# Expert row regions without a fill, padded behind the last row of each expert; one stored payload per token instead of two

## The edit

`x_rows` is no longer filled. Each region gets one more block of 256 rows (`STRIDE`), and once the totals are known SyncE writes 256 pad rows behind the last row of each expert (`sp_pads`, after unit 8's load) and one spare block early (`sp_spare`). `xr` holds one payload per token: the 8 scatters of the first choice go out, GpSimd waits until they have landed, rewrites token numbers and weights, and sends the 8 of the second. The copy of the payload (`pool_second`) goes. Mixture a stages its weights in 4 buffers, was 2, and its totals have a bank of their own, so that the last logits need not wait for the first table.

```diff
-ROWS = R * N + 8 * UW
+STRIDE = REGION + 1
+ROWS = (R * STRIDE + 1) * UW
...
-        self.stages = 4 if shared else 2
+        self.stages = 4
...
-        self.xr = [sb(f"xr{k}", [P, n, BT, 2, RW], F16) for k, n in enumerate((1, NB2 - 1))]
+        self.xr = [sb(f"xr{k}", [P, n, BT, RW], F16) for k, n in enumerate((1, NB2 - 1))]
...
+    def sp_pads(self, sp):
+
+        nc = self.core.nc
+        after(sp, self.s_tab, 2)
+        for e in range(R):
+            row = nc.values_load_multi_w_load_instructions(self.padded[0:1, e:e + 1], ...)[1][0]
+            rows = self.x_rows[bass.ds(row, UW), :].rearrange("(p t) f -> p t f", t=UT)
+            sp.dma_start(rows, self.core.pad[:, :, :].bitcast(WORD)).then_inc(self.s_pads.sem, 16)
+
+    def sp_units(self, sp):
+
+        for u in range(UNITS):
+            self.sp_unit(sp, u)
+            if u == XR:
+                self.sp_pads(sp)
...
-    def pool_second(self, pool, i):
-
-        after(pool, self.s_xl, 2 * i + 2)
-        rows = self.xr_of(i)
-        self.core.G.link(self.core.nc.gpsimd.tensor_copy(rows[:, :, 1, 0:2 * P], rows[:, :, 0, 0:2 * P]))
-
-    def pool_scatter(self, pool, i, j):
...
+    def pool_scatter(self, pool, i):
+
+        nc, G = self.core.nc, self.core.G
+        self.pool_ids(i, 0)
+        after(pool, self.s_slot, i + 1)
+        after(pool, self.s_pay, i + 1)
+        after(pool, self.s_xl, 2 * i + 2)
         for k in range(2):
...
+            if k:
+                after(pool, self.s_in[i], BT * 16)
+                self.pool_ids(i, 1)
+                G.link(nc.gpsimd.tensor_copy(self.xr_of(i)[:, :, 2 * P + 2:2 * P + 4].bitcast(F32).squeeze(2), self.second[:, i % 2, :]))
+            for j in range(BT):
+                nc.gpsimd.indirect_dma_start(self.x_rows, bass.IndirectOffsetOnAxis(self.slot[:, i, k, j:j + 1], 0),
+                                             self.xr_of(i)[:, j, :].bitcast(WORD), None).then_inc(self.s_in[i].sem, 16)
...
-        if i == NB2 - 1:
-            after(pe, self.s_tab, 1)
...
         after(dve, self.s_tanh, i + 1)
+        if i >= 2:
+            after(dve, self.s_in[i - 2], 2 * BT * 16)
...
-                    if kg in FILLED and q == 2:
-                        fill(FILLED.index(kg))
-                    if NG * NQ <= n < NG * NQ + 12 and n % 3 == 1:
-                        fill(FILLS + (n - NG * NQ) // 3)
```

More of the change, by code:

```diff
@@ L54 @@
 REGION = N // UW
-ROWS = R * N + 8 * UW
-PADS = 4
-FILLS = 4
+STRIDE = REGION + 1
+ROWS = (R * STRIDE + 1) * UW
 RW = 2 * P + 4
-FT = ROWS // P // FILLS // PADS
 XR = 8
@@ L132, in __init__ @@
         self.G = Ticks(nc.gpsimd, self.sem("gpsimd_chain"))
-        self.s_filled = [self.sem(f"slots_filled{h}") for h in range(2)]
+        self.pad = self.sb(ctx, "pad", [P, UT, RW], F16)
+        self.s_pad = self.sem("pad_rows_ready")
         self.signals = {}
@@ L339, in __init__ @@
         self.best = sb("best", [P, 2, BT])
+        self.second = sb("second", [P, 2, BT])
+        self.padded = sb("padded", [P, R], WORD)
         self.pick = sb("pick", [P, BT])
@@ L373, in __init__ @@
                                   for k in range(2))
-        self.totals = route[:, 2 * BT * R:2 * BT * R + R]
+        self.totals = [banks[:, 1, 2, 2 * UW - R:2 * UW], route[:, 2 * BT * R:2 * BT * R + R]]
         E2, J2 = 2 * E, 2 * self.jobs
@@ L389, in __init__ @@
         self.s_in = [sem(f"batch_scattered{i}", 2 * BT * 16) for i in range(NB2)]
+        self.s_spare, self.s_pads = sem("spare_block_filled", 16), sem("pads_written", 16 * R)
         self.s_xg = [sem(f"unit_rows_loaded{r}", 16 * in_ring[r]) for r in range(XR)]
@@ L432, in sp_unit @@
             after(sp, self.s_tab, 2)
+            after(sp, self.s_pads, 16 * R)
+            after(sp, self.s_spare, 16)
         b = nc.values_load_multi_w_load_instructions(
-            self.blk[0:1, u:u + 1], engines=(mybir.EngineType.SP,), min_val=0, max_val=R * REGION,
+            self.blk[0:1, u:u + 1], engines=(mybir.EngineType.SP,), min_val=0, max_val=R * STRIDE,
             skip_runtime_bounds_check_because="the number of a block of rows, at most the last")[1][0]
@@ L439, in sp_unit, with sp_spare @@
         sp.dma_start(self.xg[:, r, :, :].bitcast(WORD), rows).then_inc(self.s_xg[r].sem, 16)
+    def sp_spare(self, sp):
+        rows = self.x_rows[R * STRIDE * UW:ROWS, :].rearrange("(p t) f -> p t f", t=UT)
+        sp.wait_ge(self.core.s_pad, 1)
+        sp.dma_start(rows, self.core.pad[:, :, :].bitcast(WORD)).then_inc(self.s_spare.sem, 16)
+    def sp_pads(self, sp):
+        nc = self.core.nc
+        after(sp, self.s_tab, 2)
+        for e in range(R):
+            row = nc.values_load_multi_w_load_instructions(
+                self.padded[0:1, e:e + 1], engines=(mybir.EngineType.SP,), min_val=0, max_val=R * STRIDE * UW - UW,
+                skip_runtime_bounds_check_because="the row after an expert's last, within its region")[1][0]
+            rows = self.x_rows[bass.ds(row, UW), :].rearrange("(p t) f -> p t f", t=UT)
[5 more added lines that the diff above has]
+                self.sp_pads(sp)
     def sp_got(self, sp, n, g):
@@ L459, in pool_constants @@
         for k in range(R):
-            nc.gpsimd.memset(self.region[:, k:k + 1], float(k * N))
+            nc.gpsimd.memset(self.region[:, k:k + 1], float(k * STRIDE * UW))
         G.tick(nc.gpsimd.memset(self.seen[:, 0, :], 0.0))
@@ L473, in pool_constants, with pool_ids @@
                                 pattern=[[0, 1]], channel_multiplier=1).then_inc(self.s_const.sem, 1)
-    def pool_ids(self, i):
-        ids = self.xr_of(i)[:, :, :, 2 * P:2 * P + 2].bitcast(WORD).squeeze(3)
-        self.core.G.link(self.core.nc.gpsimd.iota(ids, [[1, BT], [N, 2]], base=i * BT, channel_multiplier=NT))
+    def pool_ids(self, i, k):
+        ids = self.xr_of(i)[:, :, 2 * P:2 * P + 2].bitcast(WORD).squeeze(2)
+        self.core.G.link(self.core.nc.gpsimd.iota(ids, [[1, BT]], base=k * N + i * BT, channel_multiplier=NT))
     def pool_biases(self, pool):
@@ L488, in pool_biases @@
         nc.gpsimd.tensor_tensor(self.b2s[:, :, :], self.b2f[:, :, :], self.b2h[:, :, :], ALU.subtract).then_inc(self.s_bias.sem, 1)
-    def pool_second(self, pool, i):
-        after(pool, self.s_xl, 2 * i + 2)
-        rows = self.xr_of(i)
-        self.core.G.link(self.core.nc.gpsimd.tensor_copy(rows[:, :, 1, 0:2 * P], rows[:, :, 0, 0:2 * P]))
-    def pool_scatter(self, pool, i, j):
[L498 to L501, removed]
-            after(pool, self.s_xl, 2 * i + 2)
-        for k in range(2):
-            nc.gpsimd.indirect_dma_start(self.x_rows, bass.IndirectOffsetOnAxis(self.slot[:, i, k, j:j + 1], 0),
-                                         self.xr_of(i)[:, j, k, :].bitcast(WORD), None).then_inc(self.s_in[i].sem, 16)
+    def pool_scatter(self, pool, i):
[3 more added lines that the diff above has]
+        after(pool, self.s_pay, i + 1)
+        after(pool, self.s_xl, 2 * i + 2)
+        for k in range(2):
+            if k:
[5 more added lines that the diff above has]
+                                             self.xr_of(i)[:, j, :].bitcast(WORD), None).then_inc(self.s_in[i].sem, 16)
     def pool_y(self, pool, u):
@@ L562, in a_hi @@
         after(act, self.s_xs, 2 * i + a + 1)
-        self.core.nc.scalar.activation(self.xr_of(i)[:, a * TPG:(a + 1) * TPG, 0, 0:P], self.xs[:, a * TPG:(a + 1) * TPG, :],
+        self.core.nc.scalar.activation(self.xr_of(i)[:, a * TPG:(a + 1) * TPG, 0:P], self.xs[:, a * TPG:(a + 1) * TPG, :],
                                        ACT.Copy).then_inc(self.s_xh.sem, 1)
@@ L571, in v_lo @@
         after(dve, self.s_xh, n + 1)
-        nc.vector.tensor_tensor(rows[:, :, 0, P:2 * P], self.xs[:, a * TPG:(a + 1) * TPG, :], rows[:, :, 0, 0:P],
+        nc.vector.tensor_tensor(rows[:, :, P:2 * P], self.xs[:, a * TPG:(a + 1) * TPG, :], rows[:, :, 0:P],
                                 ALU.subtract).then_inc(self.s_xl.sem, 1)
@@ L585, in p_turn @@
                     mm = nc.tensor.transpose(self.rturn[a][:, h, t * P:(t + 1) * P],
-                                             self.xr_of(i)[:, a * TPG + t, 0, h * P:(h + 1) * P], self.core.id16[:, :])
+                                             self.xr_of(i)[:, a * TPG + t, h * P:(h + 1) * P], self.core.id16[:, :])
             mm.then_inc(self.s_rt.sem, 1)
@@ L672, in v_place @@
         half = 0.5 / (SC * HS)
-        wt = self.xr_of(i)[:, :, :, 2 * P + 2:2 * P + 4].bitcast(F32).squeeze(3)
+        wt = self.xr_of(i)[:, :, 2 * P + 2:2 * P + 4].bitcast(F32).squeeze(2)
         after(dve, self.s_rank, i + 1)
@@ L681, in v_place @@
         after(dve, self.s_tanh, i + 1)
-        V.tick(nc.vector.tensor_scalar(wt[:, :, 0], self.gap[:, 1, :], half, half, ALU.mult, ALU.add))
-        V.link(nc.vector.tensor_scalar(wt[:, :, 1], self.gap[:, 1, :], -half, half, ALU.mult, ALU.add))
+        if i >= 2:
+            after(dve, self.s_in[i - 2], 2 * BT * 16)
```

(72 more changed lines are left out.)

## The computation

```python
x = x + _L0_gnn_ref(_layernorm(x, axis=-1), L0_gnn_h0, L0_gnn_a, L0_gnn_temp, adj, 1)
x = x + _L0_ffn_ref(_layernorm(x, axis=-1)[None], ...)[0]
x = x + _L1_gnn_ref(_layernorm(x, axis=-1), adj, L1_gnn_kernel, L1_gnn_bias, L1_gnn_beta)
x = x + _L1_ffn_ref(_layernorm(x, axis=-1)[None], ...)[0]

# graph attention: two products with U, a softmax over the 4096 x 4096 adjacency
U = softmax(where(adj > 0, leaky_relu(feat_1 + feat_2.T, 0.2), NEG_INF))
prop_u = U @ x            # first pass;  feat is made from it and thresholded
pu = U @ feat             # second pass

# a mixture: two best experts of a token, softmax of their logits as weights
top_w, top_i = top_k(xf @ Wg + bg, 2);  top_w = softmax(top_w)
for e in range(8):
    out += w_dense[:, e] * (gelu(xf @ W1[e] + b1[e]) @ W2[e] + b2[e])
```

## Where the time went without the edit

| what | value |
|---|---|
| median of 3 runs | 1328.02 us (1327.06 to 1332.36) |
| the profiled execution's own time | 1331.05 us |
| its span in the trace | 1328.9 us |
| TensorE busy | 1024.4 us, 77% |
| VectorE busy | 1053.9 us, 79% |
| ScalarE busy | 766.3 us, 58% |
| GpSimd busy | 422.1 us, 32% |
| DMA moved | 261.49 MB, mean 197 GB/s |
| HBM written | 57.07 MB |
| fill DMAs (`x_rows<-pad`) | 8 of 4420.0 KB, 25.8 us each from issue to landing |

### Its profile

The page is one execution under the profiler, slowest core; times in us unless marked ns, Lnnn a source line. Parts: engine busy times, 40 slices in busy tenths (PEclk is TensorE's granted clock), DMA queues, the critical chain, the costliest instruction groups (busy, mean ns, idle before and its releaser), DMA issues. The chain is left out here.

```text
span 1328.9 us, 38098 instructions
## 1 busy us (share of the span) xinstructions
PE 1024.4 (77%) x14777; PEld 951.3 (72%) x14777; DVE 1053.9 (79%) x2130; ACT 766.3 (58%) x1374; POOL 422.1 (32%) x421
## 2 busy tenths in 40 slices
PE   4388798878999999984699924799997111999992
PEld 4388798878999998984588823688886111888882
DVE  7498686568778978788788858999997867788885
ACT  3575475646687598562466616767773231666651
POOL 3441010111010004636776622200000577766600
PEclk9999999899999998998899967899999555999996
DMA  6367859987997722661232237789890223232114
GB/s 259 123 238 277 320 199 343 350 330 270 377 339 266 274 79 68 233 231 52 76 98 79 71 111 281 297 336 373 357 369 37 76 88 114 79 91 76 41 33 159
DMA packets 76226, 261.49 MB, mean 197 GB/s; under 512 B 11566, under 2 KB 21852, under 8 KB 55464
## 3 DMA queue, kind: packets, MB, share of 16 engines
q1 hardware_dynamic: 49448, 206.20, 42.8%
q10 hardware_dynamic: 17536, 36.21, 7.4%
q0 software_dynamic: 9088, 16.94, 3.8%
HBM read 204.06 MB, written 57.07 MB: 197 GB/s over the span
## 5 line engine op out<-in xcount | busy, mean ns | idle before, releaser
L1459 PE MATMUL banks<-rowops,m 128*128 128x130 f16 (+1 forms) x8192 | 491.0, 223 | 79.9 <-DVE m L1569 78.2
L1459 PEld LDWEIGHTS banks<-rowops,m 128*128 128x128 fp8e4 x8192 | 483.6, 99 | 86.2 <-DVE m L1569 52.9
L1331 ACT ACTIVATE pos<-f1g,col_steep 128x512 fp8e4<-128x512 f32 x512 | 322.2, 710 | 90.2 <-DVE m L1563 90.2
L1906 PE MATMUL agg<-ry,ah 128*128 128x258 f16 x1024 | 174.1, 276 | 17.4 <-ACT accg L1813 9.7
L1906 PE MATMUL agg<-ry,al 128*128 128x129 f16 x1024 | 173.4, 221 | 0.0
L1807 ACT ACTIVATE ah<-adjg 128x2048 f16<-128x2048 f32 x64 | 122.2, 1916 | 46.8 <-PE agg L1906 46.8
L1846 DVE TENSOR_TENSOR al<-adjg,ah 128x2048 f16<-128x2048 f32 x64 | 144.8, 2320 | 4.3 <-ACT ah L1807 3.4
L772 ACT ACTIVATE h32b<-banksb,b1b 128x256 f32<-128x256 f32 x220 | 92.0, 470 | 58.3 <-PE banksb L870 58.3
L1906 PEld LDWEIGHTS agg<-ry,ah 128*128 128x128 f16 x1024 | 100.4, 98 | 33.3 <-issue 11.3
L1270 POOL TENSOR_TENSOR vd<-xf,col_wd 128x512 f32<-128x512 f32 x16 | 20.8, 1301 | 286.9 <-DVE xf L1617 235.8
L1504 DVE TENSOR_SCALAR fresh<-adj 128x2048 fp8e4<-128x2048 f32 x48 | 63.0, 1312 | 52.0 <-DMA adj<-in_adj 51.9
(11 more groups left out here) (360 smaller groups left out, 1767.2 us busy)
## 6 DMA issues: line engine op xcount, KB each, us to landing
adj<-in_adj SPq DMA_DIRECT2D x96, 1024.0 KB, 5.7
adjg<-in_adj SPq DMA_DIRECT2D x64, 1024.0 KB, 7.4
x_rows<-pad ACTq DMA_DIRECT2D x8, 4420.0 KB, 25.8
adj<-x_rows SPq DMA_DIRECT2D x39, 130.0 KB, 2.1
xgb<-x_rows SPq DMA_DIRECT2D x39, 130.0 KB, 2.2
wfb<-in_L_ffn_W SPq DMA_DIRECT2D x18, 256.0 KB, 3.5
f1g<-f_row SPq DMA_DIRECT2D x16, 256.0 KB, 5.2
fresh<-in_L_ffn_W SPq DMA_DIRECT2D x16, 256.0 KB, 3.1
```

The source lines that it names most:

```text
L1331: ins = nc.scalar.activation(pos[:, n % 2, i, :], f1g[:, kg % 2, :], ACT.Sigmoid, bias=steep[:, jt:jt + 1], scale=STEEP, saturate=False)
L1459: mm = nc.tensor.matmul(sums_of(kg, t, o), m[:, n % RING, j, t * P:(t + 1) * P], operand(k, q, j, o, h), start=first, stop=last, skip_grou ...
L1906: mm = nc.tensor.matmul(bank[t][:, 0:W if part else 2 * W], (ah, al)[part][:, q % RING, jt % CJ, t * P:(t + 1) * P], ry[:, jt, 0, :] if pa ...
```

## Expected

The prediction took fills sharing DMA engines with the streamed adjacency to slow the first attention pass. Its terms, -36 - 2 + 9 = -29 us, gave 1299 us, range 1283 to 1315, with chance 0.90 of faster by over 0.5%.

## Measured

The kernel now needs 1.6% less time.

| | before | after |
|---|---|---|
| median of 4 runs, us | 1329.8 (1327.06 to 1332.36) | 1308.71 (1305.39 to 1312.78) |
| ratio, 95% interval | 1 | 0.9843 (0.9807 to 0.988) |
| the profiled execution's own time, us | 1331.05 | 1305.39 |
| its span, us | 1328.9 | 1303.6 |
| HBM written, MB | 57.07 | 23.25 |

The change takes 21.1 us off the median.

The account below looks back on a forecast made before the run.

Parts of the forecast that it names:

- The first pass: First attention pass: without fills sharing the DMA engines with the streamed adjacency, 36 us less, its last 40 us included.
- the upper bound: First attention pass: 2711 matmuls at 346 per 20 us would take 157 us, a gain of 43 us.
- the lower: First attention pass: the same matmuls at 304 per 20 us would take 178 us, a gain of 22.
- The rival: First attention pass: two adjacency buffers set the pace, nothing is won, the stops remain: 1337 us; chance of slower 0.04.
- The second pass: Start of the second attention pass, where the other four fills fall and nothing is streamed: 2 us less.
- The stop between a batch's two choices: GpSimd's scatters in both mixtures: landing of 2.3 us and two small writes cost 4 us per batch, saving a copy of about 2.
- VectorE's tables: Mixture b's start: the first unit was held to 1127.89 by these, hiding about 3 of some 7 us of stops.
- Pads are written while the ring of units waits anyway: Pad writes in the mixtures: they fall in time spent waiting anyway, with no cost entered in the sum.
- Mixture b: Stops over three batches before its first unit cost some 7 us, about 3 hidden: 4 us lost.
- table work: Extra work on tables from the change: costs 1 us.
- Mixture a: The same stop in its batch 2 costs 4 us.

## Afterwards

### Why the prediction was right, and which terms were off

The main cause of the 21 us is that the fill of 36 MB is gone. The prediction's mechanism was that its first four DMAs compete with the adjacency that the first attention pass streams, so that TensorE starves, and this is what the runs show. With the fills alone put back into the changed kernel, the first pass ended at 370.9 us as before, instead of 339.8, VectorE waited 51.3 us for the adjacency from 100 to 300 us as before, instead of 25.8, and the kernel took 1337.7 us, 0.59% more than before; by the ratios the fills cost 29 us, and all else in the change costs 8 net.

- **The first pass, forecast -36, measured -31.1.** Right in mechanism. The rate of undisturbed stretches (346 matmuls in 20 us) was the upper bound, 304 in 20 us the lower; the pass now runs at 1579 in 100 us, between them. The 5 us too many were taken from too near the upper bound. TensorE's waits for masks over both passes fell from 78.2 to 48.8 us and did not vanish.
- **The rival, that the two adjacency buffers and not the fills set the pace,** is refuted as the cause of the gain by the same run. The 25.8 us for which VectorE still waits may be theirs; that was not tried.
- **The second pass, forecast -2, measured -11.3.** The step that failed here is that only the fills were counted. The part of the diff that stages mixture a's weights in four buffers instead of two was not priced. ScalarE waited 14.8 us for weights before and 1.0 after; with two buffers alone put back it waited 13.7 again, and the stretch of the second pass that splits the weights took 158.1 us instead of 153.0 (160.0 before). The last 16 blocks of masks gained another 4.3 us. VectorE's 154 instructions of that stretch took 68.2 us before and 63.9 now, and its idle time did not change; 2.3 us of it lie in four instructions that ran beside GpSimd's copy of a payload and run alone now (rows at the end). No run puts that copy alone back at that spot, so that this is read from the trace and not shown by an experiment.
- **The stop between a batch's two choices, forecast 4 us against a copy of 2.** Right in kind, twice too dear. The wait for the landing was counted whole, 2.3 us; but that count starts with the issue, and GpSimd spends 0.97 us of it in the issue itself. It waits 1.4. A stop costs 2.1 to 2.5 us in b and a copy 2.2. Over the three batches before b's first unit 7 us were forecast; its rows are loaded 3.7 us later after the first norm (96.69 us against 92.95). Of this VectorE's tables hid 2.5, where 3 were forecast, so that TensorE's first layer began 1.2 us later. A kernel with two payloads again in all but two batches took 1310.96 us, beside 1308.71.
- **"Pads are written while the ring of units waits anyway", forecast 0.** Wrong, and the largest miss in mixture b. The ring is the set of eight buffers for the rows of units. The eight pad writes hold SyncE's queue for 6.6 us behind the load of unit 8. That load had itself waited for a late scatter of GpSimd, so the ring had no lead left: TensorE waited 1.2 us for unit 8 and 4.3 us for unit 9. Moved to just ahead of unit 17, the same writes let b run 4.1 us shorter; moved one unit ahead, they gained 4.3 in b and lost 6.6 in a.
- **Mixture b, forecast +4, measured +10.1** (with 1 more forecast for table work, in neither mixture). From the first layer's first matmul to that of the tenth unit b took 29.8 us before and 37.9 now, and from there to the last unit 92.4 in both. So 8.1 of the 10.1 us are lost around units 8 and 9: 5.5 in the two waits, the rest mostly in slower matmuls after the longer one. The first layer's later start is 1.2, and 0.9 come after the last unit.
- **Mixture a, forecast +4, measured +6.7.** The masks ended 42.4 us earlier, but GpSimd's scatters of batch 1 began only 38.6 us earlier, its chain took about as long as ever (52.2 us from there to the first load, now 51.5), and so the load came only 39.2 us earlier: the wait for the first unit's rows rose from 1.3 to 7.0 us. These are 3.2 of the 6.7. Another 0.5 lie between that load and the first layer, 2.2 in the units, 1.7 of them at a wait of 1.2 us for unit 9 behind the pads, and 0.7 after the last unit.

The sum, -29 forecast and -21 measured, came out near in part by luck: the second pass gave 9 us more than forecast, the first pass 5 less, and the mixtures cost 9 more. The median also shows 4 us less gain than the two executions that this account is read from.

### What to carry to other kernels

Look at what a bulk write runs beside, not at its own landing: four fills cost some 31 us beside a stream that TensorE waits for, and with four more issued after the stream's last load the next pass took only 2 us longer. Work that is moved from many places to one queue holds that queue: price it by the queue's lead over its reader at that spot, and put it where the lead is longest and not where the queue happens to wait. Even there the pad writes still cost 1.9 us in b. Price every line of a diff, also the buffer count that rides along: here it was worth 3 to 5 us.

### What the runs showed of the hardware

With a fill in flight the DMA engines' share reached 1.04 at 396 GB/s, in the kernel before (columns as in the windows above):

```profile
200.00:220.00 20.00, 17.68 (x277) 17.50 (x275) 9.91 (x14) 15.23 (x27) 0.00 (x0) 0.91 1.04 396
```

The same 20 us of the changed kernel:

```profile
200.00:220.00 20.00, 20.00 (x346) 20.00 (x344) 16.04 (x37) 9.42 (x18) 1.01 (x1) 1.00 0.72 274
```

With the fill 396 GB/s against 274, and 277 matmuls against 346. From 100 to 300 us a block of the adjacency took 6.6 us (median) from issue to landing with the fills, 6.2 with the fills put back and 4.9 without: the loads that TensorE depends on were slowed by the write beside them.

A long pause of TensorE cost more than its length. In the changed kernel's timeline of b, six first-layer matmuls take 0.83 us after a wait of 1.19 us, and 1.46 us after one of 4.30. The granted clock is 1.00, the level of 2.4 GHz, from 1100 to 1120 us, and 0.90 on average from 1120 to 1130, so that for a part of these 10 us the lower level (1.2 GHz) held:

```profile
1119.98 0.83 PE L900 MATMUL banksb<-xgtb,w1b 128*128 128x256 f16 x6 [0.17 <-issue]
...
1127.42 0.40 PE L889 MATMUL banksb<-id,xgb 128*128 128x128 f16 x4 [4.30 <-DMA xgb<-x_rows]
1127.99 1.46 PE L900 MATMUL banksb<-xgtb,w1b 128*128 128x256 f16 x6 [0.18 <-issue]
```

VectorE's instructions took longer beside GpSimd's copies. In the kernel before, while mixture a's last masks are made, four instructions take 3.50 us around a copy of a payload:

```profile
606.86 3.50 DVE L1624 SCALAR_TENSOR_TENSOR x<-xf,col_wb,x 128x128 f32<-128x128 f32 x4
608.04 1.90 POOL L494 COPY kept<-kept 128x2048 f16<-128x2048 f16 x1
```

In the changed kernel the same four take 1.16 us, with no copy beside them:

```profile
566.78 1.16 DVE L1631 SCALAR_TENSOR_TENSOR x<-xf,col_wb,x 128x128 f32<-128x128 f32 x4
```

With two payloads again in the changed kernel a copy falls on another instruction, which ends just behind it after 1.80 us:

```profile
523.29 1.88 POOL L531 COPY kept<-kept 128x2048 f16<-128x2048 f16 x1
523.46 1.80 DVE L675 TENSOR_TENSOR rowops<-rowops 128x64 f16<-128x64 f32 x1
```

Without the copy, in the changed kernel, that one takes 0.22 us:

```profile
519.11 0.22 DVE L662 TENSOR_TENSOR rowops<-rowops 128x64 f16<-128x64 f32 x1
```

Over a longer stretch the effect is less clear: from the first to the last norm of b's four batches VectorE took 72.7 and 73.7 us in the two kernels with a copy in each batch, and 69.4 to 71.0 in the six without. The Trainium skill, "Advanced Engine Details and Errata", Mode Summary, says that VectorE's second port is shared with GpSimd, and that GpSimd's instructions and VectorE's two-port ones interfere or block each other. These rows agree with that as far as they go; whether the slowed instructions used the second port no run shows.
